# Graph attention over three hops: queries staged in PSUM, one product per unit of four tiles, and hop 0's head sums computed during hop 2

## What was changed

- Hop 1: ScalarE copies the unit's queries into a PSUM bank; the product is one VectorE operation of four tiles a unit, and it reads the finished running sums `acc` in place of the scaled states. Scaled states have three PSUM banks in place of five.
- Hop 2: ScalarE scales the queries by the norm (64 numbers an edge) into PSUM, a unit ahead, and no longer the states; the product is one operation a unit, straight from the gathered states. A gather's buffer is freed by the product.
- Hop 0's head sums are made by VectorE in hop 2, eight units behind, and written over the queries; `kv` is loaded there. The output steps copy them from there with a DMA.
- The chain runs over two hops' sums (128 wide), as hop 1's sums come from finished running sums. Output rows are written in `Q` in place of a ring of 12.

```diff
+HOP_OF = (0, 2, 1)
...
-        rowf = ring("rows", [P, EH, D], NR, s_hops)
+        kve, kq = ring("kv_again", [P, EH, 2 * D], 3, s_hops), sb("kq", [P, EH, D], F32, s_hops)
+        scf = sb("scores", [P, EH * HEADS], F32, s_hops)
...
-        pwd, phd = bank[0:5], bank[5:7]
-        pwx, phx, pxx = bank[4:6], (bank[6], bank[3]), bank[7]
+        pwd, pqd, phd = bank[0:3], bank[3:5], bank[5:7]
+        pqx, phx, pxx = bank[4:6], (bank[6], bank[3]), bank[7]
         pso, pTo, pxo = bank[0:2], bank[2], bank[3]
...
+            def load_kv(u):
+
+                wait(sync, g0_set, u - 2)
+                sync.dma_start(kve[u % 3][:, :, :], by_slot(d_kv)[:, u * EH:(u + 1) * EH, :]).then_inc(ef_in[u % 3], 16)
...
-                sync.dma_start(gg[u % RB][:, 1, :, :], by_slot(d_g[1])[:, c, :]).then_inc(back_in[u % RB], 16)
-                wait(sync, g0_set, u - RB + 1)
-                sync.dma_start(kvf[u % RB][:, :, :], by_slot(d_kv)[:, c, :]).then_inc(back_in[u % RB], 16)
+                sync.dma_start(gg[u % RB][:, 2, :, :], by_slot(d_g[1])[:, c, :]).then_inc(back_in[u % RB], 16)
+                sync.wait_ge(g0_set, u + 1)
+                sync.dma_start(gg[u % RB][:, 0, :, :], Q[:, c, :]).then_inc(back_in[u % RB], 16)
                 wait(sync, turned_f, u - RB + 1)
                 sync.dma_start(thf[u % RB][:, :, :], by_slot(d_tab)[:, c, 0:D]).then_inc(back_in[u % RB], 16)
                 m = u // 2
                 sync.wait_ge(g_kept[m % 2], 16 * len(range(m % 2, GROUPS, 2)) + landed(m, m % 2, 2))
-                sync.dma_start(gg[u % RB][:, 2, :, :], by_slot(d_g[2])[:, c, :]).then_inc(back_in[u % RB], 16)
+                sync.dma_start(gg[u % RB][:, 1, :, :], by_slot(d_g[2])[:, c, :]).then_inc(back_in[u % RB], 16)
...
+                u = g + 2 - E0 - GLAG
+                if 0 <= u < CU:
+                    load_kv(u)
...
-                    wait(pool, weighted, (hop - 1) * T + EH * (u - 4 + 1))
+                    if hop == 1:
+                        wait(pool, weighted, EH * (u - 4 + 1))
+                    elif u >= 4:
+                        pool.wait_ge(multiplied, CU + u - 4 + 1)
...
-                        in_=rowf[u % NR][:, k, :], in_offset=None,
+                        in_=Q[:, t, :], in_offset=None,
...
-                    if 0 <= u < CU:
-                        pw = pwd if hop == 1 else pwx
-                        if hop == 2 and u == 0:
-                            act.wait_ge(g_done, GROUPS)
+                    if hop == 1 and 0 <= u < CU:
+                        wait(act, multiplied, u - 1)
+                        act.activation(pqd[u % 2][:, 0:W], flat(Q[:, u * EH:(u + 1) * EH, :]), ACT.Copy)
                         for k in range(EH):
                             t = u * EH + k
                             act.wait_ge(tile_in[t % RG], state_no(hop, t))
-                            wait(act, multiplied, (hop - 1) * T + t - len(pw) + 1)
-                            act.activation(pw[t % len(pw)][:, :], mg[u % 4][:, k, :], ACT.Copy,
+                            wait(act, acc_h, t - len(pwd) + 1)
+                            act.activation(pwd[t % len(pwd)][:, :], mg[u % 4][:, k, :], ACT.Copy,
                                            scale=wn12[:, t:t + 1]).then_inc(weighted, 1)
                     if hop == 1 and u == CU:
                         act.wait_ge(carried, 2)
                         act.activation(crow[:, :], bank[7][:, :], ACT.Copy).then_inc(crow_set, 1)
+                    if hop == 2 and 0 <= u + 1 < CU:
+                        v = u + 1
+                        act.wait_ge(multiplied, CU + max(v - 1, 0))
+                        if v == 1:
+                            act.wait_ge(g_done, GROUPS)
+                        for k in range(EH):
+                            t = v * EH + k
+                            ins = act.activation(pqx[v % 2][:, k * D:(k + 1) * D], Q[:, t, :], ACT.Copy,
+                                                 scale=wn12[:, t:t + 1])
+                        ins.then_inc(weighted, 1)
...
                         t = u * EH + k
-                        ins = act.activation(gm[u % 2][:, k, :], gg[u % RB][:, HOPS - 1, k, :], ACT.Copy,
+                        ins = act.activation(gm[u % 2][:, k, :], gg[u % RB][:, 1, k, :], ACT.Copy,
...
                 u = f - 3
                 if 0 <= u < CU:
                     act.wait_ge(added, u + 1)
-                    wait(act, row_put[u % 3], landed(u - NR, u % 3, 3, 16 * EH))
-                    act.activation(flat(rowf[u % NR][:, :, :]), pso[u % 2][:, 0:W], ACT.Copy).then_inc(rows_set, 1)
+                    act.activation(flat(Q[:, u * EH:(u + 1) * EH, :]), pso[u % 2][:, 0:W], ACT.Copy).then_inc(rows_set, 1)
...
-                u, pw = t // EH, pwd if hop == 1 else pwx
-                vec.tensor_tensor(ihj(pr[u // 2 % 2][:, u % 2 * EH + t % EH, :]), ihj(pw[t % len(pw)][:, :]),
-                                  over_j(Q[:, t, :]), ALU.mult).then_inc(multiplied, 1)
+            def by_query(u, states, queries):
+
+                out = pr[u // 2 % 2][:, u % 2 * EH:(u % 2 + 1) * EH, :]
+                vec.tensor_tensor(out.rearrange("p k (h i j) -> p (k h) i j", h=HEADS, i=HD),
+                                  states.rearrange("p k (h i j) -> p (k h) i j", h=HEADS, i=HD),
+                                  queries.rearrange("p (c i) -> p c i", i=HD).unsqueeze(3).to_broadcast(
+                                      [P, EH * HEADS, HD, HD]), ALU.mult).then_inc(multiplied, 1)
 
...
                     u = g - start
                     if 0 <= u < CU:
                         m, i = u // 2, (hop - 1) * GROUPS + u // 2
-                        pw = pwd if hop == 1 else pwx
                         if u % 2 == 0:
                             wait(vec, headed, (i - 1) if m < 2 and hop == 2 else ((hop - 1) * GROUPS + m - 1))
                         if hop == 1:
                             wait(vec, m1_kept[u % 3], landed(u - 3, u % 3, 3))
-                        for k in range(EH):
-                            t = u * EH + k
-                            c = (hop - 1) * T + t
-                            vec.wait_ge(weighted, c + 1)
-                            if hop == 1:
+                            for k in range(EH):
+                                t = u * EH + k
                                 before = acch[u % 3][:, k - 1, :] if k else acch[(u - 1) % 3][:, EH - 1, :]
+                                vec.wait_ge(weighted, t + 1)
                                 wait(vec, acc_h, t)
                                 vec.scalar_tensor_tensor(acch[u % 3][:, k, :], before, same[:, t:t + 1],
-                                                         pw[t % len(pw)][:, :], ALU.mult, ALU.add).then_inc(acc_h, 1)
-                            if hop == 2 or u < LAST or k < EH - 2:
-                                by_query(hop, t)
-                        if hop == 1 and u == LAST:
-                            for k in range(EH - 2, EH):
-                                by_query(hop, u * EH + k)
+                                                         pwd[t % len(pwd)][:, :], ALU.mult, ALU.add).then_inc(acc_h, 1)
+                            vec.wait_ge(acc_h, EH * (u + 1))
+                            by_query(u, acch[u % 3][:, :, :], pqd[u % 2][:, 0:W])
+                        else:
+                            for k in range(EH):
+                                t = u * EH + k
+                                vec.wait_ge(tile_in[t % RG], state_no(hop, t))
+                            vec.wait_ge(weighted, T + u + 1)
+                            by_query(u, mg[u % 4][:, :, :], pqx[u % 2][:, 0:W])
                     if u == 6:
                         vec.wait_ge(got, 16 * hop)
                         step(vec.tensor_tensor(ihj(xrow[:, :]), ihj(xrow[:, :]), over_j(Q[:, 0, :]), ALU.mult))
                         step(vec.tensor_reduce(gx[:, hop - 1, :], xrow[:, :].rearrange("p (h i j) -> p h j i", h=HEADS, i=HD),
                                                AX.X, ALU.add))
+
+                u = g - E0 - GLAG
+                if 0 <= u < CU:
+                    o = slice(u * EH, (u + 1) * EH)
+                    vec.wait_ge(ef_in[u % 3], landed(CU - 1, u % 3, 3) + landed(u, u % 3, 3))
+                    step(vec.tensor_tensor(kq[:, :, :], kve[u % 3][:, :, 0:D], Q[:, o, :], ALU.mult))
+                    step(vec.tensor_reduce(scf[:, :], kq[:, :, :].rearrange("p t (h i) -> p (t h) i", i=HD), AX.X, ALU.add))
+                    vec.tensor_tensor(Q[:, o, :].rearrange("p t (h j) -> p t h j", j=HD),
+                                      kve[u % 3][:, :, D:2 * D].rearrange("p t (h j) -> p t h j", j=HD),
+                                      scf[:, :].rearrange("p (t h) -> p t h", h=HEADS).unsqueeze(3).to_broadcast(
+                                          [P, EH, HEADS, HD]), ALU.mult).then_inc(g0_set, 1)
 
                 f = F_STEP.get(g)
                 if f is None:
...
```

(44 more changed lines are left out.)

## What the kernel has to compute

```python
for hop in range(3):
    if hop == 0:
        Kj = relu(K[row] + ef)
        M = segment_sum(norm * einsum('ehi,ehj->ehij', Kj, V[row]), col)
    else:
        M = segment_sum(norm * M[row], col)
    H = einsum('nhi,nhij->nhj', Q, M)
    nrm = sqrt(sum((H / sqrt_d) ** 2, axis=-1))
    hidden = hidden + hopwise[hop + 1] * H / maximum(1, nrm)[..., None]
```

## The kernel as it stood

| | before |
|---|---|
| time, median of 3 runs | 1666.32 us (1665.83 to 1671.27) |
| profiled execution, its own time | 1666.23 us |
| its span in the trace | 1664.4 us |
| VectorE busy | 1411.9 us (85%) |
| PE / ScalarE / GpSimd busy | 1282.9 / 1091.3 / 1191.9 us |

### One profiled run, no edit

How to read it: one execution, slowest core, us unless ns; L and a number is a source line. 1 busy time by engine, 2 the same in 40 slices (tenths; PEclk the granted TensorE clock), 3 DMA queues, 4 the chain that set the end, 5 groups by cost and what they waited for, 6 DMA issues and landing times. The chain is left out here.

```text
span 1664.4 us, 22235 instructions
## 1 busy us (share of the span) xinstructions
PE 1282.9 (77%) x5842; PEld 797.2 (48%) x5842; DVE 1411.9 (85%) x2657; ACT 1091.3 (66%) x2992; POOL 1191.9 (72%) x1185
## 2 busy tenths in 40 slices
PE   4888888889888477778827777785778889888673
PEld 3666666566666344455513233332333335555452
DVE  6888988899998479999989999994656678999994
ACT  4998998699999555555535555545777766555552
POOL 7777777777775177777637777766766776777776
PEclk8999999899999789988868999987999899888997
DMA  4455554476666379999957888884433465666660
GB/s 135 101 129 116 128 128 123 119 173 163 161 152 147 95 221 333 324 334 320 331 192 281 317 301 309 305 304 114 114 114 108 116 181 160 177 178 176 173 173 16
DMA packets 282083, 313.84 MB, mean 189 GB/s; under 512 B 169105, under 2 KB 198665, under 8 KB 269670
## 3 DMA queue, kind: packets, MB, share of 16 engines
q1 hardware_dynamic: 225030, 246.39, 48.0%
q0 software_dynamic: 56928, 66.04, 15.7%
HBM read 214.54 MB, written 161.32 MB: 226 GB/s over the span
## 5 line engine op out<-in xcount | busy, mean ns | idle before, releaser
L608 POOL DMA_INDIRECT state<-state_hop,slot_of_src x392 | 392.0, 1000 | 135.4 <-issue 112.6
L870 PE MATMUL bank<-product,ident 128*128 128x512 f32 (+1 forms) x800 | 383.8, 638 | 128.0 <-DVE product L1237 127.8
L795 ACT ACTIVATE bank<-state,norm 128x512 f32<-128x512 f32 x392 | 254.6, 681 | 163.8 <-DMA state<-state_hop,slot_of_src 131.0
L1237 DVE TENSOR_TENSOR product<-bank,queries 128x512 f32<-128x512 f32 x392 | 263.0, 691 | 104.5 <-ACT bank L795 99.7
L870 PEld LDWEIGHTS bank<-product,ident 128*128 128x128 f32 x800 | 161.2, 206 | 344.1 <-issue 186.5
L584 POOL DMA_INDIRECT row_of_src<-node_rows,pos_int x196 | 195.3, 996 | 103.6 <-issue 58.2
L570 POOL DMA_INDIRECT x_edges<-in_x,dst_tiles x196 | 205.9, 1051 | 59.9 <-issue 58.8
L570 POOL DMA_INDIRECT x_edges<-in_x,src_tiles x196 | 199.9, 1020 | 62.6 <-issue 56.7
L624 POOL DMA_INDIRECT out<-rows,dst_out x196 | 192.4, 982 | 67.8 <-issue 53.3
L1443 DVE SCALAR_TENSOR_TENSOR acc<-acc,same_as_before,bank 128x512 f32<-128x512 f32 x196 | 146.5, 748 | 10.9 <-ACT bank L795 10.3
L1231 DVE SCALAR_TENSOR_TENSOR acc<-acc,same_as_before,bank 128x512 f32<-128x512 f32 x196 | 148.0, 755 | 0.0
(11 more groups left out here) (224 smaller groups left out, 2858.3 us busy)
## 6 DMA issues: line engine op xcount, KB each, us to landing
state_hop<-acc SPq DMA_DIRECT2D x96, 1024.0 KB, 4.7
x_nodes<-in_x SPq DMA_DIRECT2D x49, 256.0 KB, 4.6
src_row<-in_src_row SPq DMA_DIRECT2D x49, 256.0 KB, 3.6
out<-out_rows SPq DMA_DIRECT2D x49, 256.0 KB
dst_row<-in_dst_row SPq DMA_DIRECT2D x49, 256.0 KB, 3.5
kv_rows<-kv SPq DMA_DIRECT2D x49, 256.0 KB
gg<-head_sums SPq DMA_DIRECT2D x98, 128.0 KB
kv_back<-kv_rows SPq DMA_DIRECT2D x49, 256.0 KB
```

Source lines behind the costliest of these rows:

```text
L608: pool.indirect_dma_start(out=mg[u % 4][:, k, :], out_offset=None, in_=d_m[hop - 1], in_offset=bass.IndirectOffsetOnAxis(ap=sidx[:, t:t + ...
L795: act.activation(pw[t % len(pw)][:, :], mg[u % 4][:, k, :], ACT.Copy, scale=wn12[:, t:t + 1]).then_inc(weighted, 1)
L870: ins = ten.matmul(ph[:, 0:k * D].rearrange("p (c j) -> p c j", j=HD), ident[:, :], part, start=(r == 0), stop=(r == HD - 1))
L1237: vec.tensor_tensor(ihj(pr[u // 2 % 2][:, u % 2 * EH + t % EH, :]), ihj(pw[t % len(pw)][:, :]), over_j(Q[:, t, :]), ALU.mult).then_inc(mul ...
```

## Measured

| | before | after |
|---|---|---|
| time, median | 1668.09 us (1665.83 to 1671.27, 4 runs) | 1684.34 us (1679.34 to 1687.55, 4 runs) |
| profiled execution, its own time | 1666.23 us | 1679.34 us |
| its span in the trace | 1664.4 us | 1677.6 us |
| VectorE busy | 1411.9 us | 1403.0 us |
| PE / ScalarE / GpSimd busy | 1282.9 / 1091.3 / 1191.9 us | 1270.9 / 1026.3 / 1201.2 us |

What follows compares the result with a forecast made beforehand. GpSimd was taken to set the pace where the change acts, VectorE just under it: 1666.3 + 3 (hop 1) - 5 (hop 2) - 7 (output) = 1657, about 1658 us, between 1648 and 1674.

Steps and rivals of the forecast that it cites:

- Who sets the pace in hop 1: Hop 1: GpSimd's gathers set the pace at 5.21 us a unit of four tiles, VectorE just under at 5.0 us.
- Four accumulates in a row: Hop 1 on VectorE: each costs its full 0.75 us and a small gap, near 0.775 us, 3.1 us a unit.
- slow case: Hop 1: dependence costs 0.1 us an accumulate, unit 5.6 us, hop 1 some 16 us longer, kernel 1674 us; slower: chance 0.16.
- One product of 2,048 elements: Hop 1 on VectorE: one product a unit takes about 2.2 us against 4 x 0.60; unit becomes 5.3 us.
- Hop 2, where 5 of the 9 us: Hop 2: ScalarE scales 64 elements a tile, not 512; 5 of 9 us of GpSimd's waits on ScalarE are won.
- The output, where 7 of the 8 us: Output: VectorE drops well below GpSimd's 5.1 us a unit; 7 of 8 us go at the start, scatters stay 1.28 us.

## Review

### Why the prediction was wrong

The forecast was 1658 us, faster; measured were 1684.34 us, slower by 0.9% (ratio 1.0093). The main cause is hop 1. The states lie in tiles of 128 edges, four tiles are a unit, and VectorE adds each tile to a running sum (an accumulate) and multiplies it by the queries (a product). With one product for four tiles, the four accumulates follow each other directly, and each needs the result of the one before. They start 0.85 us apart, where an accumulate and an independent operation start 0.65 us apart. A unit costs VectorE 5.53 us in place of 5.02, more than the 5.21 us that GpSimd's four gathers need, and hop 1 grew from 270.2 to 286.7 us. With every accumulate made onto the sum two tiles back (other sums, but the same operations in the same order), the starts were 0.66 us apart, hop 1 took 270.0 us and the kernel 1667.61 us.

- **Who sets the pace in hop 1: right for the kernel before.** GpSimd did, at 5.21 us a unit, with VectorE just under it; that left 0.19 us a unit before the roles change.
- **Four accumulates in a row, put at 0.75 us and a small gap, "near 0.775 us", each: the step that failed.** They start 0.85 us apart: the full 0.75 us and a gap of 0.10 us, not 0.03 (0.03 is right only for the product behind the last one). Three times 0.85, 0.77 and 2.21 us are 5.53 us and not 5.3, and over 49 units hop 1 grew by 16.5 us in place of 3. The row that showed it stood in the trace of before: two accumulates in a row at hop 1's end, 1.59 us, which is 0.85 us from start to start, as throughout hop 1 of the kernel after. The prediction used it only for its slow case (a unit of 5.6 us, hop 1 longer by some 16 us, 1674 us); for its sum it took a smaller gap and named no row for it.
- **One product of 2,048 elements, about 2.2 us: right.** It was the author's estimate, for which the prediction names no row; measured were 2.21 us. Against 4 x 0.60 us it saved 0.19 us a unit; the dependence that it laid bare cost 3 x 0.20 + 0.12 = 0.7 us a unit.
- **Hop 2, where 5 of the 9 us that the gathers wait beyond the usual gap were to be won: direction right, size low.** The 9 us went in full; gathers that took longer gave 2.4 us back; 266.6 us became 260.0.
- **The output, where 7 of the 8 us lost at its start were to be won and the scatters were to stay as they are: wrong in sign.** VectorE did become free of it (an output step takes 4.03 us in place of 5.10), and 3.2 of the 8 us were won. But the 196 scatters cost 8.1 us more of GpSimd's time: 1.17 in place of 0.97 us for every third over most of the output, and the output grew by 4.9 us. So the time lies 10 us above even the slow case, whose hop 1 came true.

In the kernel after all 47 scatters that took over 0.1 us more had started while a VectorE operation with two operands from SBUF was running. In one and the same kernel a scatter took 1.15 us when started 0.65 us into a 768-wide multiply with both operands in SBUF, and 0.97 when started 0.63 us into one with the second operand in PSUM. A long operation with one operand held nothing here: in the kernel before, 24 scatters started 0.37 to 0.40 us into a sum over 768 elements, whose successor starts at 0.86 us, and took 0.97 or 0.98 us. Nor does every start beside an operation with two operands count: in the kernel before, 21 scatters that started within 0.01 us of the multiply's start took 0.97 us, and so did 17 that started 0.06 or 0.07 us into a chain step. What it is in a scatter that is held, and by what, no run here shows.

Before the change few scatters were held (three by more than 0.1 us). VectorE's output step took 5.10 us, just what four scatters take, and the scatters kept the same places in it for about 20 steps at a time, places where they were not held. After it, at 4.03 us a step, three scatters that would take 3.83 us are drawn out to VectorE's period. That this falling into step is what makes the loss is a reading of the timelines and not shown by a run: with that multiply's factors moved to PSUM the scatters ran into other operations, and three still took 4.03 us.

Every accumulate here signals a semaphore in all these kernels; what differs is the operation waited for. With the wait (and the operand) moved one tile further back the starts are 0.66 us apart, with both on the operation directly before 0.85 us.

Two causes were ruled out: ScalarE supplying states too slowly through three PSUM banks in place of five (with a fourth bank hop 1 took 288.7 us in one run, and ScalarE's long waits in hop 1 were for VectorE), and the reciprocal holding the scatters (when it read from PSUM, they stayed at 1.17 us).

### What to carry to other kernels

An operation between two that depend on each other can be free, as here: a unit with one product a tile between the accumulates took VectorE 5.03 us, with one product behind all four 5.53. Before merging small operations into a large one, look at how far their starts are apart and what they hide, and count the chain that is left bare at its start-to-start time with the dependence, from a row where two of them do follow each other. If such a row stands in the trace, believe it before a smaller gap that no row shows. And time freed on VectorE moved its operations against GpSimd's indirect DMAs, which here were issued back to back: with VectorE's output step at 4.03 us in place of 5.10, 47 scatters in place of three were longer by more than 0.1 us, all of them started while an operation with two operands from SBUF ran. Ask what such a shift brings together.

### What the runs showed of the hardware

- A VectorE accumulate of 512 elements (sum in SBUF, addend in PSUM) lasted 0.75 us. An independent product started 0.65 us behind its start (kernel before), another accumulate that did not wait for it 0.66 us (two tiles back), the four-tile product that waited for it 0.77 to 0.78 us, and another accumulate that waited for it 0.85 us (kernel after).
- GpSimd's scatters were held when they started 0.03 to 0.65 us into a VectorE multiply of 768 elements with both operands in SBUF, until 0.82 to 0.83 us after the multiply's start (its successor mostly started 0.87 us after it): started 0.03 us into it a scatter took 0.80 us more, started 0.40 us into it 0.42 us more, started 0.63 us into it 0.20 us more. Started within 0.01 us of its start, it was not held (0.97 us, 21 times in the kernel before), and the multiply's successor then started 0.91 us behind it. With the second operand in PSUM six scatters started 0.05 to 0.63 us into the multiply and took 0.97 us.
- Three scatters, 3.83 us if free, took 4.03 us, the period of VectorE's step, in the kernel after and in the two in which an operand was moved to PSUM.
